# Expert biases kept split and spread by small row transfers, and an int8 operand rounded on other engines

## The edit

The biases of all experts are loaded once, into rows of one tile: one row for each group, half, kind (gate or up) and expert. They are split into two packed tiles, the high and the low parts, at the start. For every step four small transfers from these tiles, issued by GpSimd once the bias matmuls of three steps before are through, put the rows in the four quadrants; each group has its own place and semaphore. The per-expert instructions of the split are gone. Of the rhs block, the maxima are taken in the first step and not the second, its load is issued ahead of that step's down weights, the scales follow unit 5 and not unit 9 of the second step, the product with the inverse scale is VectorE's, the clip stays GpSimd's, and the rounding is two ScalarE instructions after unit 9. The convolution's bias goes to another tile, at another time.

```diff
         dist = sb("dist", [N, 8, NE])
-        bias_raw = sb("bias_raw", [P, FF // 2])
-        bias = sb("bias", [P, FF // 2], F32R)
+        bias_hi = sb("bias_hi", [12 * NE, HALF], F32R)
+        bias_lo = sb("bias_lo", [12 * NE, HALF], F32R)
+        bias = sb("bias", [P, NG, HALF], F32R)
         ones_r = sb("ones_r", [P, N], F32R)
-        odd = sb("odd", [P, 2])
         ident = sb("ident", [P, P])
...
         s_hrow = sem("s_hrow")
-        s_odd = sem("s_odd")
-        s_raw0 = sem("s_raw0")
         s_braw = sem("s_braw")
         s_bhi = sem("s_bhi")
-        s_bias = sem("s_bias")
+        s_blo = sem("s_blo")
+        s_bias = [sem(f"s_bias{g}") for g in range(NG)]
         s_open = sem("s_open")
...
         BIAS_LOADS = 16 * 4 * NG
+        def bias_row(e, g, kind, hb):
+            return (2 * g + hb) * 2 * NE + kind * NE + e
+        def bias_parts(v):
+            whole = 4 * 2 * NE
+            return v[0:whole, :], v[whole:12 * NE, 0:group_width(NG - 1) // 2]
         ROW_LOADS = 16 * (len(VECTORS) + 1)
...
                     load_wide(e, g, i, raw_slot(t, 2 + i), W1[s // NG:NE])
+                if s == 1:
+                    sp.wait_ge(s_rq, 4 * e + 1)
+                    sp.dma_start(rblk, rhs_blocks[e]).then_inc(s_rblk, 16)
                 for i in range(2):
...
                     load_down(e, s - 1, i, raw_slot(t, 4 + i))
-                if s == 1:
-                    sp.wait_ge(s_rq, 4 * e + 1)
-                    sp.dma_start(rblk, rhs_blocks[e]).then_inc(s_rblk, 16)
...
-            def load_bias(e):
-                for i in range(4):
-                    v = (bg, b1)[i // 2]
-                    rows = bias_raw[B * i:B * i + 2, :]
-                    for g in range(NG):
-                        c0, w = GROUPS[g][0] * P, group_width(g) // 2
-                        nc.gpsimd.dma_start(rows[:, c0 // 2:c0 // 2 + w],
-                                            v[e, c0 + i % 2 * w:c0 + (i % 2 + 1) * w].partition_broadcast(2)
-                                            ).then_inc(s_braw, 16)
+            def load_biases():
+                for g in range(NG):
+                    for hb in range(2):
+                        for kind, v in enumerate((bg, b1)):
+                            w = group_width(g) // 2
+                            c, row = GROUPS[g][0] * P + hb * w, bias_row(0, g, kind, hb)
+                            nc.gpsimd.dma_start(bias_lo[row:row + NE, 0:w].bitcast(F32), v[:, c:c + w]).then_inc(s_braw, 16)
+            def spread_bias(t):
+                e, g = t // NG, t % NG
+                w = group_width(g) // 2
+                if t >= NG:
+                    pool.wait_ge(s_open, t - NG + 1)
+                for r, part in enumerate((bias_hi, bias_lo)):
+                    for hb in range(2):
+                        row = bias_row(e, g, 0, hb)
+                        nc.gpsimd.dma_start(bias[B * hb + r:B * hb + r + 2 * B + 1:2 * B, g, 0:w],
+                                            part[row:row + NE + 1:NE, 0:w]).then_inc(s_bias[g], 16)
...
             link(nc.gpsimd.tensor_copy(ident_b[:, :], ident[:, :]))
-            nc.gpsimd.memset(bias_raw[:, :], 0.0).then_inc(s_raw0, 1)
             nc.gpsimd.memset(ones_b[:, :], 1.0).then_inc(s_const, 1)
...
             small_loads()
-            pool.wait_ge(s_raw0, 1)
-            load_bias(0)
             pool.wait_ge(s_const, 6)
...
             last.then_inc(s_1h, 1)
+            load_biases()
...
-            def rhs_round(e):
-                blk_q = rhs_q.rearrange("p k (b n) -> p b k n", n=P)[:, e, :, :]
-                pool.wait_ge(s_rinv, e + 1)
-                nc.gpsimd.tensor_tensor(rblk, rblk, rinv[:, 0:1, :].to_broadcast([P, KD, P]),
-                                        ALU.mult).then_inc(s_rq, 1)
+            def rhs_clip(e):
                 pool.wait_ge(s_rq, 4 * e + 2)
                 nc.gpsimd.tensor_scalar(rblk, rblk, INT8_MAX, -INT8_MAX, ALU.min, ALU.max).then_inc(s_rq, 1)
-                pool.wait_ge(s_rq, 4 * e + 3)
-                nc.gpsimd.tensor_scalar(rblk, rblk, ROUND, ROUND, ALU.add, ALU.subtract).then_inc(s_rq, 1)
-                pool.wait_ge(s_rq, 4 * e + 4)
-                nc.gpsimd.tensor_copy(blk_q, rblk).then_inc(s_rq, 1)
-                pool.wait_ge(s_rq, 4 * e + 5)
+            pool.wait_ge(s_blo, 1)
+            spread_bias(0)
+            spread_bias(1)
+            spread_bias(2)
             early_tenants_gone(pool)
             pool.sem_inc(s_rq, 1)
-            for e in range(NE):
-                pool.wait_ge(s_bias, e + 1)
-                if e < NE - 1:
-                    load_bias(e + 1)
-                else:
-                    nc.gpsimd.dma_start(bias_raw[0:1, 0:D], gcn_b.partition_broadcast(1)).then_inc(s_gcnb, 16)
-                rhs_reduce(e)
-                rhs_round(e)
+            for t in range(NG, LAST_STEP + 1):
+                spread_bias(t)
+                if t % NG == 1:
+                    rhs_reduce(t // NG - 1)
+                if t % NG == 2:
+                    rhs_clip(t // NG - 1)
+            rhs_reduce(NE - 1)
+            rhs_clip(NE - 1)
+            pool.wait_ge(s_tr, LAST_STEP + 1)
+            nc.gpsimd.dma_start(h_row[0:1, :], gcn_b.partition_broadcast(1)).then_inc(s_gcnb, 16)
...
-            def bias_high(e):
-                act.wait_ge(s_braw, BIAS_LOADS * (e + 1))
-                nc.scalar.activation(bias[:, :], bias_raw[:, :], ACT.Copy, scale=odd[:, 1:2]).then_inc(s_bhi, 1)
+            def rhs_round(e):
+                act.wait_ge(s_rq, 4 * e + 3)
+                nc.scalar.activation(rblk, rblk, ACT.Copy, bias=ROUND).then_inc(s_rq, 1)
+                act.wait_ge(s_rq, 4 * e + 4)
+                nc.scalar.activation(rhs_q.rearrange("p k (b n) -> p b k n", n=P)[:, e, :, :], rblk, ACT.Copy,
+                                     bias=-ROUND).then_inc(s_rq, 1)
...
                 split(0, 0, j)
-            act.wait_ge(s_raw0, 1)
-            act.wait_ge(s_odd, 2)
-            bias_high(0)
+            act.wait_ge(s_braw, BIAS_LOADS)
+            for hi, raw in zip(bias_parts(bias_hi), bias_parts(bias_lo)):
+                nc.scalar.copy(hi, raw.bitcast(F32)).then_inc(s_bhi, 1)
             act.wait_ge(s_o, 2 * LO + 2)
...
                 more = not isinstance(t, int) or t < LAST_STEP
-                if s == 2 and more:
-                    act.wait_ge(s_open, t + 1)
-                    bias_high(e + 1)
                 for j in range(8, 12):
                     split(e, s, j)
+                    if s == 2 and j == 9:
+                        rhs_round(e)
                 if more:
...
             nc.vector.tensor_copy(ones_r[:, :], ones[:, 0:N])
-            nc.vector.reduce_sum(odd[:, 0:1], ident[:, 1:P:2], AX.X).then_inc(s_odd, 1)
-            dve.wait_ge(s_odd, 1)
-            nc.vector.tensor_scalar(odd[:, 1:2], odd[:, 0:1], -2.0, 1.0, ALU.mult, ALU.add).then_inc(s_odd, 1)
             edge_rows()
...
-            def bias_low(e):
-                dve.wait_ge(s_bhi, e + 1)
-                nc.vector.scalar_tensor_tensor(bias[:, :], bias_raw[:, :], odd[:, 0:1], bias[:, :].bitcast(F32),
-                                               ALU.mult, ALU.add).then_inc(s_bias, 1)
             for j in range(3):
                 split(0, 0, j)
-            bias_low(0)
+            dve.wait_ge(s_bhi, 2)
+            for hi, lo in zip(bias_parts(bias_hi), bias_parts(bias_lo)):
+                last = nc.vector.tensor_tensor(lo, lo.bitcast(F32), hi.bitcast(F32), ALU.subtract)
+            last.then_inc(s_blo, 1)
             for hf in range(2):
...
                 nc.vector.tensor_copy(rscale[:, bass.ts(e, P)], rmax)
+                dve.wait_ge(s_rinv, e + 1)
+                nc.vector.tensor_tensor(rblk, rblk, rinv[:, 0:1, :].to_broadcast([P, KD, P]), ALU.mult).then_inc(s_rq, 1)
...
                     split(e, s, j)
+                    if s == 1 and j == 9:
+                        rhs_maxima(e)
                     if s == 2 and j == 5:
-                        rhs_maxima(e)
-                    if s == 2 and j == 9:
                         rhs_scales(e)
...
                 split(e, s, 11)
-                if s == 2 and (not isinstance(t, int) or t < LAST_STEP):
-                    bias_low(e + 1)
                 if not isinstance(t, int) or t < LAST_STEP:
...
                 t, w = NG * e + s, group_width(s % NG) // 2
-                pe.wait_ge(s_bias, e + s // NG + 1)
-                first = GROUPS[s % NG][0] * P // 2
+                pe.wait_ge(s_bias[s % NG], 64 * (e + s // NG) + 64)
                 for i in range(4):
                     rows = slice(B * i, B * i + 2)
-                    last = nc.tensor.matmul(tbank[i][0:N, 0:w], ones_r[rows, :], bias[rows, first:first + w],
+                    last = nc.tensor.matmul(tbank[i][0:N, 0:w], ones_r[rows, :], bias[rows, s % NG, 0:w],
                                             start=True, stop=False)
...
```

(2 more changed lines are left out.)

## The program it belongs to

```python
for e in range(8):        # Wg, W1: [8, 1024, 2736]   W2: [8, 2736, 1024]
    h = silu(xs @ Wg[e] + bg[e]) * (xs @ W1[e] + b1[e])
    out = out + we[:, e:e + 1] * (h @ W2[e] + b2[e])
...
rhs_scale = max(max(abs(rhs), axis=0), 1e-12) / 127       # rhs: [1024, 1024]
q_rhs = clip(round(rhs / rhs_scale), -127, 127)
```

## Where the time went without the edit

| | |
|---|---|
| median time, 3 runs | 1002.14 us |
| the profiled execution, its own time | 1004.76 us |
| its span | 1002.9 us |
| TensorE matmul busy | 939.1 us (94%) |
| VectorE busy | 828.2 us (83%) |
| ScalarE busy | 583.2 us (58%) |
| GpSimd busy | 263.6 us (26%) |
| mean busy share of the DMA engines, 528 to 620 us | 0.95 |
| TensorE matmul busy, 528 to 620 us | 91.53 of 92.00 us, granted clock 1.00 |

### Its profile

How to read it: one execution, slowest core, us unless ns; L and a number is a source line. 1 busy time by engine, 2 the same in 40 slices (tenths; PEclk the granted TensorE clock), 3 DMA queues, 4 the chain that set the end, 5 groups by cost and what they waited for, 6 DMA issues and landing times.

```text
span 1002.9 us, 12677 instructions
## 1 busy us (share of the span) xinstructions
PE 939.1 (94%) x4746; PEld 692.6 (69%) x4746; DVE 828.2 (83%) x615; ACT 583.2 (58%) x486; POOL 263.6 (26%) x211
## 2 busy tenths in 40 slices
PE   4899998999899999998999999999999998999885
PEld 4899754668567866685668666866677666667653
DVE  4765776878987998899788988998899879988964
ACT  1021264666657766776677757776677657666630
POOL 6720000200700075007000840192029204200510
PEclk9779998899899999998999999999999999999977
DMA  9999985778899998999999989989998989899600
GB/s 258 323 235 212 252 298 201 282 268 324 308 334 354 350 368 319 367 350 333 333 378 349 356 327 344 401 317 367 325 396 305 384 308 377 324 374 359 238 1 16
DMA packets 117529, 308.74 MB, mean 308 GB/s; under 512 B 7900, under 2 KB 44912, under 8 KB 117504
## 3 DMA queue, kind: packets, MB, share of 16 engines
q1 hardware_dynamic: 98656, 293.22, 81.3%
q10 hardware_dynamic: 15360, 14.68, 6.4%
q0 software_dynamic: 3488, 0.50, 0.4%
HBM read 307.98 MB, written 0.39 MB: 307 GB/s over the span
## 4 chain that ended last, share of the span: by engine, by line
PE 33%; DVE 25%; DMA 24%; issue 11%; ACT 6%; ACTq 1%; DVEq 0%; SPq 0%
DMA ring<-in_L_ffn_W_dram 21%; PE bank L1450 18%; DVE w_lo L1061 15%; PE bank L1464 5%; ACT w_hi L723 4%; PE bank L1288 4%; DVE h_row L1122 2%; PE bank L1295 1%; DMA ring<-in_L_gnn_wiv_dram 1%; DMA ring<-in_L_gnn_wk_dram 1%; DVE bias L1066 1%; DVE ring L981 1%; DVE h_lo L1141 1%; PE bank L1424 1%; DMA ring<-in_L_gnn_wq_dram 1%
## 5 line engine op out<-in xcount | busy, mean ns | idle before, releaser
L1061 DVE TENSOR_TENSOR w_lo<-ring,w_hi 128x2048 fp32r<-128x2048 f32 (+2 forms) x288 | 612.4, 2163 | 102.4 <-ACT w_hi L723 102.2
L723 ACT CAST w_hi<-ring 128x2048 fp32r<-128x2048 f32 (+2 forms) x288 | 489.9, 1737 | 252.1 <-DMA ring<-in_L_ffn_W_dram 115.0
L1450 PE MATMUL bank<-w_hi,x_hi 128*96 128x512 f32 (+1 forms) x768 | 196.5, 378 | 0.0
L1450 PE MATMUL bank<-w_lo,x_hi 128*96 128x512 f32 (+1 forms) x768 | 193.9, 375 | 2.2 <-DVE w_lo L1061 2.1
L1450 PE MATMUL bank<-w_hi,x_lo 128*96 128x512 f32 (+1 forms) x768 | 192.9, 373 | 0.0
L1450 PEld LDWEIGHTS bank<-w_lo,x_hi 128*96 128x96 f32 x768 | 123.3, 164 | 43.8 <-DVE w_lo L1061 8.7
L1450 PEld LDWEIGHTS bank<-w_hi,x_lo 128*96 128x96 f32 x768 | 124.6, 164 | 37.4
L1450 PEld LDWEIGHTS bank<-w_hi,x_hi 128*96 128x96 f32 x768 | 120.8, 164 | 38.8 <-issue 4.4
L606 POOL PARTITION_ALL_REDUCE arena<-arena x8 | 17.1, 2134 | 454.1 <-DVE arena L1147 454.1
L1464 PE MATMUL bank<-w_lo,h_hi 128*96 128x512 f32 (+1 forms) x340 | 95.4, 399 | 7.3 <-DVE w_lo L1061 6.7
L611 POOL TENSOR_TENSOR arena<-arena 128x1024 f32<-128x1024 f32 x8 | 76.3, 9543 | 79.4 <-issue 71.5
(11 more groups left out here) (213 smaller groups left out, 682.4 us busy)
## 6 DMA issues: line engine op xcount, KB each, us to landing
ring<-in_L_ffn_W_dram SPq DMA_DIRECT2D x72, 2048.0 KB, 9.4
ring<-in_L_ffn_Wg_dram SPq DMA_DIRECT2D x32, 2048.0 KB, 8.8
ring<-in_L_ffn_Wg_dram SPq DMA_DIRECT2D x16, 1376.0 KB, 9.0
ring<-in_L_ffn_W_dram SPq DMA_DIRECT2D x16, 1376.0 KB, 6.8
ring<-in_L_gnn_wo_dram SPq DMA_DIRECT2D x2, 2048.0 KB, 14.4
arena<-in_L_ffn_rhs_dram SPq DMA_DIRECT2D x8, 512.0 KB, 10.8
ring<-in_L_ffn_W_dram SPq DMA_DIRECT2D x8, 512.0 KB, 4.3
ring<-in_L_gnn_wq_dram ACTq DMA_DIRECT2D x16, 128.0 KB, 7.4
```

Source lines behind the costliest of these rows:

```text
L723: nc.scalar.copy(hi, raw).then_inc(s_hi, 1)
L1061: nc.vector.tensor_tensor(lo, raw, hi.bitcast(F32), ALU.subtract).then_inc(s_lo, 1)
L1450: last = nc.tensor.matmul((gate_banks, up_banks)[kind][hb][0:N, 0:w], xp[:, k, :], part[:, i, hb * w:(hb + 1) * w], start=False, stop=(par ...
```

## A guess before measuring

TensorE was taken to bound the expert steps, with the DMA engines close behind. From 1002.1 us, 6.5 us won at the bias split and 1.6 us given back at ScalarE made 997 us, range 990 to 1006 us.

## Timing with the edit

Faster: a run takes 0.6% less time than it did.

The kernel after the change takes 995.73 us (median of 5 runs, 993.61 to 998.12), beside 1002.14 us before on the same chip (5 runs, 998.63 to 1003.67). The ratio is 0.994, with a 95% interval from 0.991 to 0.9969: 6 us faster, clear of noise. The profiled execution took 995.73 us, its span is 994.0 us.

The account below looks back on a forecast made before the run.

Parts of the forecast that it names:

- TensorE bounds the expert steps, and only time in which it waits can be won: Expert steps: matmuls busy nearly throughout at full clock, weights just in time through ScalarE and VectorE; only TensorE's waits winnable.
- The wait for the split costs 5 to 8 us: Bias matmuls, once per expert for seven experts, wait for VectorE's 1.63 us split instruction; removing this wins 5 to 8 us.
- VectorE loses 1.63 us per expert and ScalarE 1.43 us: Per expert, VectorE is rid of 1.63 us and ScalarE of 1.43 us; neither entered the sum separately.
- The product moves to VectorE at about 1.1 us: VectorE gains the int8 product, by size half of a 2.16 us subtraction, about 1.1 us.
- moved work off the path: GpSimd's work was said to be off the path, and so was most of what moves; no size given.
- Unit 10 slips by 0.8 us for ScalarE's rounding, 1.6 us in all: Two roundings of about 1.1 us before unit 10, idle 1.39 us there; 0.2 us given back per expert, 1.6 for eight.
- The strongest way to the other side is the clip on GpSimd: Clip, 5.3 us, between product and rounding stalls ScalarE before unit 10; 16 us lost, 1012 us; slower by over 0.2%: 0.18.

## Review

### Why the prediction was right in its sum, and wrong in its terms

**The outcome and its cause.** 997 us were forecast and 995.73 us measured, and that the sum came so near is in part luck: its gain and what it gave back were both put too low. The main cause of the gain is that the biases are no longer split once per expert: with the bias change alone the kernel took 990.3 us beside 1005.2 us, ratio 0.9835 [0.9769, 0.9901], and with GpSimd's int8 work held back besides 990.33 us, ratio 0.9856 [0.9808, 0.9904]. That is 15 us. The int8 rework on top of it takes 8 to 10 us back (0.994 against these two), which leaves the 6 us measured. The two are not sums of independent parts, for the int8 rework alone, with the biases as before, also won 6 us (0.9939 [0.9914, 0.9963]).

**"TensorE bounds the expert steps, and only time in which it waits can be won": too narrow.** From the first to the last step its matmuls are busy for 737.0 of 753.7 us, but busy is not unhindered. Steps of the same work, the first of each expert, took 34.6 us at best, with TensorE busy throughout, and up to 37.4 us; one of 36.71 us has 35.77 us of busy time at the full granted clock and only 0.94 us of recorded waits. Weights go by DMA, ScalarE, VectorE and TensorE through three raw slots, and by the program a slot is loaded again only when VectorE has made its low part, so an instruction of VectorE in between can delay loads as well.

**"The wait for the split costs 5 to 8 us": the wait was real, its price too high, and the work behind it left out.** The 5.0 us of waits went to nothing. But with the split's VectorE instruction only put after unit 7 instead of after unit 11, so that nobody waits for it, the kernel won 3.4 us (ratio 0.9966 [0.9934, 0.9999]), and TensorE's waits for low parts rose from 8.8 to 14.1 us. With the split gone altogether it won 15 us. The prediction saw that VectorE loses 1.63 us per expert and ScalarE 1.43 us, and gave neither a price: this is the term that was mis-sized most. Which of the two brings the rest was not measured apart.

**"The product moves to VectorE at about 1.1 us": right in size, again without a price.** It takes 1.23 us. Cut to an eighth of its length it gave 5 us back (ratio 0.9889 [0.9858, 0.9921]), and the 2.03 us maxima, which the prediction took for moved work off the path, gave 7.6 us back when cut in the same way (0.9864 [0.9826, 0.9902]). They stand ahead of units 10 and 11 of the first step, where TensorE then waits about 0.5 us, once or twice in seven of the eight experts (before the change, in three); with the short maxima these waits were gone.

**"Unit 10 slips by 0.8 us for ScalarE's rounding, 1.6 us in all": the mechanism did not show, the sum was too small.** The two instructions take 1.06 us each, as estimated, and no second step of the profile has a wait of TensorE at unit 10. What the int8 rework gave back, 8 to 10 us, shows at VectorE: the product at unit 6 and the maxima, by the two runs above.

**"The strongest way to the other side is the clip on GpSimd": not in this kernel, but real.** The prediction priced it at 5.3 us from the wrong row: that instruction is the rounding. The clip's row was

```profile
L614 POOL TENSOR_SCALAR arena<-arena 128x1024 f32<-128x1024 f32 x8 | 23.6, 2954 | 0.8
```

or 2.95 us, and after the change it takes 1.93 us in the mean (1.16 to 2.43). ScalarE does not wait for it, but VectorE pays: in five of eight experts the subtraction of unit 7 beside it took 2.42 us instead of 1.58, and TensorE waited 0.2 us. Started instead beside four subtractions in a row, in a variant of the kernel after with the int8 instructions near their old places, the clip took 9.61 us, ScalarE stood 4.70 us, and the kernel took 1007.98 us, ratio 1.0049 [1.0028, 1.007]: the loss that had been named, at another order of instructions.

**What looked like the cause in the trace, and was not the main one.** Before, GpSimd's product drew out VectorE's subtraction of unit 11 in three of seven experts (3.54 us instead of 2.28), TensorE waited 1.4 and 1.15 us, and twice its granted clock fell to half behind that. With GpSimd's work held back until the next step had begun all of this was gone, and the time was 1003.52 us beside 1005.2 us, ratio 0.9977 [0.9948, 1.0006]: at most 5 us. A step with the low clock took 34.9 us instead of 31.8, but the next one 34.6 us instead of 35.3 to 37.4.

**Why the two parts do not add.** The profiles give an account, each from one execution. Time from the first to the last step's bias matmuls, in us, by first, second and third steps of all experts, and VectorE's busy time in it:

| kernel | ratio | first | second | third | VectorE busy |
|---|---|---|---|---|---|
| before | 1 | 287.3 | 206.1 | 260.3 | 658.6 |
| biases alone | 0.9835 | 284.3 | 202.6 | 255.6 | 649.4 |
| int8 rework alone | 0.9939 | 292.6 | 202.1 | 253.2 | 646.3 |
| after (both) | 0.994 | 290.2 | 202.0 | 253.1 | 633.6 |
| after, int8 instructions near their old places | 1.0049 | 280.9 | 199.5 | 269.0 | 628.4 |

Either part takes 8 to 11 us off the second and third steps, and both together take no more than the rework alone; in the first steps the rework costs 5 to 6 us, with the biases changed or not. The last column also says what the gain is not: the amount of VectorE's work alone. The kernel after has 15.8 us less of it than the one with the biases alone and is slower, and the last row has least of all and is slowest.

**What stays open.** How the 12 us that the split's removal won beyond its wait are shared out between VectorE's instruction, ScalarE's and the places of both. The runs price two of the rework's instructions where they stand; what its ScalarE part costs was not taken apart. The profiles are single executions, some several us beside the median of their kernel, so differences of a few us between their stretches are not proof by themselves.

### What to carry to other kernels

When weights reach TensorE just in time through other engines, the waits recorded before a change do not price it: here moving the waited-for instruction won 3 us, removing it, with ScalarE's half, 15 us. Nor does the sum of work on one engine: the same instructions at two sets of places made 11 us of difference, one kernel being faster than the kernel before and the other slower. So price each instruction at the place where it will stand, and by a run in which only it is made short. Before adding up waits and low-clock stretches, look at the length of the next step, which may give a part of them back. And measure two changes made together apart: here the half that rearranged the int8 work took back most of what the other half won.

### What the runs showed of the hardware that was not expected

- A GpSimd product of 128 x 1024 took 2.69 us where it ran beside a VectorE instruction that reads PSUM, and it was VectorE whose next subtraction took 3.54 us instead of 2.28. Beside a row of VectorE instructions with two SBUF operands it took 13.6 to 17.6 us while these kept their length, and it ended 2.3 us after VectorE's first pause (0.14 to 0.36 us) or PSUM read. By the profile, a start 0.14 or 0.45 us ahead of the next such subtraction did not let it go first, a start 1.30 us ahead did.
- A clip of the same block took from 1.04 to 9.61 us in one and the same kernel, by what VectorE was doing.
- Of the kernel before's 208 subtractions of 2048 columns 23 took 2.68 to 4.28 us instead of 2.29; with the product, rounding and conversion off GpSimd none did. VectorE's 288 subtractions fell from 612.4 to 592.2 us with the int8 rework alone and to 589.8 us with the whole change, at the same instructions.
- TensorE's granted clock fell to its lower level (1.2 GHz) for 6.8 us after two waits of 1.4 and 1.15 us close together in two experts, and not in a third with the same two waits. In two other variants it fell three times for 3.4 us behind a wait of 1.4 us with no bias wait after it.
